# Layer 0: the logarithm at one subtracted inside the sum for dt, POOL's first-normalisation steps behind the remainder, and the second normalisation's transposes later on PE

**Trace summary.** One profiled execution on the slowest core, in us unless ns is written; L12 is line 12 of the kernel. 1 busy time (PEld: TensorE's weight loads), 2 busy tenths in 40 slices (PEclk: granted clock), 3 DMA queues, 4 the chain that ended last, 5 costly groups with the idle time before them and its releaser, 6 DMA issues. The chain is left out here.

```text
span 1714.5 us, 23835 instructions
## 1 busy us (share of the span) xinstructions
PE 1370.4 (80%) x9154; PEld 1023.5 (60%) x9154; DVE 1156.5 (67%) x1100; ACT 669.7 (39%) x1321; POOL 361.1 (21%) x351
## 2 busy tenths in 40 slices
PE   5627588887989797978892268999999999998896
PEld 1115476676767575756671245677777777676665
DVE  4559999999999999998734425646464646453432
ACT  2256354555555464634321304242424242424141
POOL 0002120404040402111002111323232323232112
PEclk9758799899989899999995668999999999999797
DMA  9431111111121121210004644343434352525110
GB/s 377 143 124 50 62 69 62 63 73 38 50 92 50 61 81 61 81 49 32 1 19 151 145 64 119 70 114 73 109 70 113 66 114 65 117 51 119 26 40 19
DMA packets 62025, 140.77 MB, mean 82 GB/s; under 512 B 14417, under 2 KB 32337, under 8 KB 53777
## 3 DMA queue, kind: packets, MB, share of 16 engines
q1 hardware_dynamic: 61968, 140.00, 28.5%
HBM read 113.76 MB, written 25.69 MB: 81 GB/s over the span
## 5 line engine op out<-in xcount | busy, mean ns | idle before, releaser
L670 DVE TENSOR_TENSOR_SCAN l_w<-l_dA,l_w 128x2048 f32<-128x2048 f32 x64 | 282.5, 4414 | 1.3 <-ACT l_dA L524 0.4
L727 PE MATMUL ys<-l_w,l_ident 128*128 128x256 f32 x1024 | 251.4, 402 | 38.0 <-DVE l_w L676 38.0
L727 PEld LDWEIGHTS ys<-l_w,l_ident 128*128 128x128 f32 x1024 | 206.1, 203 | 89.1 <-DVE l_w L676 43.2
L524 ACT ACTIVATE l_dA<-l_dt,l_A 128x255 f32<-128x255 f32 x512 | 210.5, 500 | 46.5 <-DVE l_dt L657 44.8
L743 PE MATMUL gu<-l_h2h,w 128*128 128x256 f32 (+1 forms) x704 | 190.2, 308 | 13.5 <-POOL l_h2l L504 6.9
L743 PE MATMUL gu<-l_h2l,w 128*128 128x256 f32 (+1 forms) x704 | 174.0, 285 | 0.0
L753 PE MATMUL op<-w,l_hh 128*128 128x512 f32 (+1 forms) x352 | 170.6, 614 | 0.0
L1304 DVE TENSOR_REDUCE l_nm<-l_bank 128x6 f32<-128x768 f32 x128 | 118.1, 952 | 75.2 <-PE l_bank L1399 74.8
L488 POOL TENSOR_TENSOR l_mr<-l_mv,l_minus_one 128x2 f32<-128x2 f32 x16 | 34.9, 2182 | 623.3 <-DVE l_mv L625 622.5
L743 PEld LDWEIGHTS gu<-l_h2h,w 128*128 128x128 f32 (+1 forms) x704 | 134.0, 190 | 27.1 <-issue 10.4
L676 DVE TENSOR_TENSOR l_w<-l_w,l_Cb 128x2048 f32<-128x2048 f32 x64 | 148.2, 2315 | 0.0
(11 more groups left out here) (190 smaller groups left out, 2705.9 us busy)
## 6 DMA issues: line engine op xcount, KB each, us to landing
l_Bb<-s_bc SPq DMA_DIRECT2D x16, 1024.0 KB, 4.6
l_Cb<-s_bc SPq DMA_DIRECT2D x16, 1024.0 KB, 6.8
wm<-in_wmod SPq DMA_DIRECT2D x6, 2048.0 KB, 13.5
l_Qs<-s_qk SPq DMA_DIRECT2D x96, 128.0 KB, 5.0
l_Ks<-s_qk SPq DMA_DIRECT2D x96, 128.0 KB, 7.0
raw<-in_w SPq DMA_DIRECT2D x8, 1024.0 KB, 13.0
s_qk<-l_rph SPq DMA_DIRECT2D x32, 256.0 KB, 2.2
s_qk<-l_rpl SPq DMA_DIRECT2D x32, 256.0 KB, 2.5
```

The costliest lines, as they stand in the source:

```text
L524: ins = act.activation(dA[:, s, n, 1:T], dt[:, k, 1:T], ACT.Exp, scale=A[:, k, h * NH + n:h * NH + n + 1])
L670: dve.tensor_tensor_scan(ws, dA[:, i % DR].rearrange("p n t -> p (n t)"), ws, 0.0, ALU.mult, ALU.add).then_inc(scanned.sem, 1)
L727: ins = pe.matmul(ys[:, k], ident[:], w[:, s, n], start=False, stop=(h == HALF - 1 and k % 2 == 1 and n == NH - 1), skip_group_check=True)
```

**Timings so far.**

- median of 3 runs: 1710.91 us (1709.24 to 1726.25)
- profiled execution: its own time, its span: 1716.29 us, 1714.5 us
- busy over the span: PE 80%, DVE 67%, ACT 39%, POOL 21%
- mean granted PE clock: 0.888 of full speed

**Reference program.**

```python
def _L0_attn_ref(x, A_log, D, x_proj_w, dt_proj_w, dt_proj_b):
    A = -jnp.exp(A_log)
    xp = jnp.einsum('bld,rd->blr', x, x_proj_w)
    dt_in = xp[..., :DT_RANK]
    B = xp[..., DT_RANK:DT_RANK + D_STATE]
    C = xp[..., DT_RANK + D_STATE:]
    dt = jax.nn.softplus(jnp.einsum('blr,dr->bld', dt_in, dt_proj_w) + dt_proj_b)
    dA = jnp.exp(dt[..., None] * A)
    dBx = dt[..., None] * B[:, :, None, :] * x[..., None]
...
def _L0_ffn_ref(x, Wg, Wu, Wd, ag, au, ad):
    gate = jnp.einsum('bsh,ih->bsi', x, Wg) * ag
    up = jnp.einsum('bsh,ih->bsi', x, Wu) * au
    h = jax.nn.silu(gate) * up
    out = jnp.einsum('bsi,hi->bsh', h, Wd) * ad
...
h = _layernorm(x, axis=-1) * (1 + ca) + sa
x = x + ga * _L0_attn_ref(h, ...)
h = _layernorm(x, axis=-1) * (1 + cb) + sb
x = x + gb * _L0_ffn_ref(h, ...)
```

**Patch.** The product that puts small values to zero is gone; instead the logarithm of one, as ACT computes it, is made once and subtracted in the sum for dt. POOL takes the four steps of the next batch's first normalisation at norm1, which in a body pass comes behind h2, and not at stats1. The last tiles of batch bo (inner, late + c) come ahead of norm2 on all engines, and PE's transposes of the second normalisation are a part of their own, lift, behind the last down projections and directly ahead of h2.

```diff
--- before.py
+++ after.py
@@ -290,6 +290,7 @@
         eps = sb("eps", [P, TT])
         minus_one = sb("minus_one", [P, 1])
         scrap = sb("scrap", [P, 1])
+        ln_one = sb("ln_one", [P, 1])
 
         xa = sb("xa", [P, TT, D])
         ln = xa[:].rearrange("p a (c t) -> p (a c) t", c=2)
@@ -348,7 +349,7 @@
         xp_ps, xp_ready = S("xp_ps", 1), S("xp_ready", 1)
         z_ps, z_ready = S("z_ps", 1), S("z_ready", 1)
         e_ready, u_ready = S("e_ready", 1), S("u_ready", 1)
-        l_ready, lz_ready = S("l_ready", 1), S("lz_ready", 1)
+        l_ready = S("l_ready", 1)
         c_ready, zc_ready = S("c_ready", 1), S("zc_ready", 1)
 
         dt_ready, dtx_ready = S("dt_ready", 1), S("dtx_ready", 1)
@@ -389,10 +390,10 @@
                         part("keep", bo, 0)
                     if bf is not None:
                         part("gate", bf, 0)
+                if c < 2 and bo is not None:
+                    part("inner", bo, late + c)
                 if c == 1 and bf is not None:
                     part("norm2", bf, 0)
-                if c < 2 and bo is not None:
-                    part("inner", bo, late + c)
                 if c == 2 and bo is not None:
                     part("out", bo, 0)
                 if bf is not None:
@@ -406,6 +407,7 @@
                     if c == 0:
                         part("x1", bf, 0)
                     if c == 1:
+                        part("lift", bf, 0)
                         part("h2", bf, 0)
                     for m in tiles_of[c][1]:
                         part("inner", bf, m)
@@ -495,7 +497,7 @@
                 pool.tensor_tensor(mr[:], mr[:], rs[:], ALU.mult).then_inc(mr_ready[j].sem, 1)
 
             def part(step, b, i):
-                if step == "stats1":
+                if step == "norm1":
                     rsqrt(b, 0, mv1, ve1, rs1, mr1)
                 elif step == "x1":
                     rsqrt(b, 1, mv2, ve2, rs2, mr2)
@@ -509,6 +511,7 @@
         def _(act):
             act.wait_ge(const_in.sem, 80)
             act.wait_ge(set_up.sem, 4)
+            act.activation(ln_one[:], minus_one[:], ACT.Ln, scale=-1.0).then_inc(set_up.sem, 1)
             act.activation(A[:], A[:], ACT.Exp).then_inc(a_ready.sem, 1)
             act.wait_ge(a_ready.sem, 1)
             act.mul(A[:], A[:], -1.0).then_inc(a_ready.sem, 1)
@@ -608,13 +611,13 @@
             for s in (hh_ready, scanned, w_ready, x2_ready):
                 dve.sem_inc(s.sem, s.ahead)
             dve.wait_ge(const_in.sem, 80)
-            dve.wait_ge(set_up.sem, 4)
+            dve.wait_ge(set_up.sem, 5)
 
             a0, a1 = vecs[:, 2 * KT:2 * KT + MI], vecs[:, 2 * KT + MI:2 * KT + 2 * MI]
             dve.tensor_scalar(a0, a0, 0.5, None, ALU.mult).then_inc(set_up.sem, 1)
-            dve.wait_ge(set_up.sem, 5)
+            dve.wait_ge(set_up.sem, 6)
             dve.tensor_tensor(a1, a1, a0, ALU.mult).then_inc(set_up.sem, 1)
-            dve.wait_ge(set_up.sem, 6)
+            dve.wait_ge(set_up.sem, 7)
 
             def stats(b, j, src, bn, mv):
                 for t in range(TT):
@@ -650,11 +653,10 @@
                 elif step == "dt":
 
                     wait(dve, l_ready, b, 1)
-                    dve.scalar_tensor_tensor(ln, ln, 1e-9, ln, ALU.is_gt, ALU.mult).then_inc(lz_ready.sem, 1)
-                    wait(dve, lz_ready, b, 1)
                     wait(dve, zc_ready, b, 1)
                     before(dve, dA_ready, b, CH)
-                    dve.tensor_tensor(dt[:], ln, zr[:], ALU.add).then_inc(dt_ready.sem, 1)
+                    dve.scalar_tensor_tensor(dt[:], ln, ln_one[:, 0:1], zr[:], ALU.subtract, ALU.add
+                                             ).then_inc(dt_ready.sem, 1)
                     wait(dve, dt_ready, b, 1)
                     wait(dve, h_ready, b, 1)
                     before(dve, b_ready, b, CH)
@@ -783,7 +785,7 @@
                             for k in range(KT):
                                 ins = pe.transpose(tp[:, t, k * P:(k + 1) * P], yt[:, k, t * P:(t + 1) * P], ident[:])
                         ins.then_inc(yT_ps.sem, 1)
-                    elif step == "norm2":
+                    elif step == "lift":
                         wait(pe, xn_ready[1], b, 1)
                         wait(pe, x1_ready, b, 1)
                         to_features(xr).then_inc(lnT_ps[1].sem, 1)
```

**Predicted.** DVE was taken to bound layer 0. Five loop passes +20 us, the pass ahead +6, three other removed products -3.7 and the last pass with scans some -3 summed to +20 us: 1731 us, range 1708 to 1743.

**Outcome.** Run time went up by 1.7%.

The changed kernel takes 1742.53 us in the median (1742.16 to 1744.61); the kernel before took 1710.45 us beside it. The ratio is 1.0168, with a 95% interval of 1.0109 to 1.0228: slower by about 29 us, or 32 us from the two medians.

What follows compares the result with a forecast made beforehand.

Steps and rivals of the forecast that it cites:

- sum of +20 us: Whole kernel: loop passes +20 us, the pass ahead +6, three other products -3.7, the last pass with scans some -3.
- The main cause: On ACT in a loop pass: norm1 waits for POOL's four steps behind the remainder, starting at 602.9 instead of 597.13 us.
- The length of the wait: In a loop pass: scan 3's decays, the tanh and scan 3 move by 5.8 us with norm1.
- The removed product: On DVE in layer 0: one operation of 1.22 us goes in each of eight batches, 9.7 us to be had.
- Later waits give back 0.5 us in a pass: On DVE in a loop pass: waits after the late tanh shrink, giving back perhaps 0.5 us.
- the remainder still starts where it did: On POOL in a loop pass: its input is there at about 595, so it still starts near 597.05 us.
- A loop pass was put at +4.1 us: Each of five loop passes: 5.8 us later, less 1.2 for the product and 0.5 for later waits; five passes 20 us.
- The pass ahead of the loop: The pass before the five loop passes, with no output step: put at 6 us of added time.
- the last pass with scans: There some 3 us come back, as the tanh of the last tile no longer waits behind norm2.
- The strongest way to the other side: On POOL: the remainder takes a gap before 595, norm1 isn't late, the removed products show: 1700 us; no chance of its own.

**Why the direction was right and the size too small.**

The prediction was 1731 us, slower, out of a sum of +20 us; measured were 1742.53 us, +32 us, at the upper end of its range of 1708 to 1743. The main cause is the one it named. Of the sum, the five loop passes (those in which the last tiles, the scans, the feed-forward net and the next projections of four batches run together) came out 7 us larger than put down, and the last batch cost 4.6 us that the sum did not have.

**The main cause.** POOL's four steps for the next batch's first normalisation were put behind the remainder of h2. On ACT that normalisation (norm1) stands ahead of scan 3's decays and the first tanh, and DVE, the busiest engine of layer 0, needs both. In each loop pass DVE's wait for that tanh grew from 0.69 to 6.38 us. Four kernels with the new form of dt and the last tiles ahead give the two orders:

| median us | transposes early | transposes late |
|---|---|---|
| POOL's steps ahead of the remainder | 1704.75 | 1712.43 |
| POOL's steps behind the remainder | 1734.91 | 1742.53 |

Beside the kernel with 1704.75 the kernel before took 1714.0 us, beside the others 1710.5 to 1711.0. POOL's order costs about 30 us wherever the transposes stand, the late transposes some 3 to 8 us (3 and 7 by the ratios to the kernel before, 8 by the medians). And the changed kernel with norm1 alone moved behind the decays and the tanh on ACT took 1712.74 us, the same as with POOL's steps put back: POOL's late steps cost nothing measurable once nobody on DVE's path waits for them.

**The length of the wait: right in size, the start of the chain not.** The prediction had the remainder start where it started before, and norm1, decays and tanh move by 5.8 us in a loop pass. DVE's wait grew by 5.7. But counted from DVE's output step, norm1 started 0.17 us behind it before and 6.62 after, 6.45 us later: the remainder began some 0.8 us late, and most of that shows not in the wait but in DVE's product with C, which it held for 0.7 us. That the two numbers agree so closely is in part luck.

**The removed product: right.** The trace has all eight, at 1.22 us each, 9.7 us; with the new form of dt alone the kernel took 1701.72 us against 1711.01, 9.3 us less. It was hidden here under the larger loss.

**"Later waits give back 0.5 us in a pass", and "the remainder still starts where it did": wrong, the main steps that failed.** A loop pass was put at +4.1 us. From the x1 sum (DVE's sum that ends the scan half of a batch) of batch 1 to that of batch 6, five passes, DVE took 466.9 us before and 494.7 after, 5.5 us more for each pass. Nothing was given back; DVE's other waits, nearly all for PE's down projections, in fact grew, from 2.2 to 4.8 us over the five passes, 0.5 us a pass. No run shows why they grew. The other part is that the remainder began later than supposed and ran into DVE. The prediction gave the last down projection 2 us and the transposes 1. Ahead of the last down projection PE had stood 4.48 us for DVE's last tile, and from 604.4 to 609.7 us its granted clock was 0.50, the 1.2 GHz level (busy time by stretch in the changed kernel):

```profile
604.40:609.70 5.30, 5.30 (x13) 3.13 (x14) 5.30 (x2) 0.00 (x0) 0.00 (x0) 0.50 0.00 0
```

(columns: stretch, its length, busy us of PE, PE's weight loads, DVE, ACT and POOL, then the granted clock.) The last down projection took 3.78 us where one took 1.88 from 598.04 us on, at a granted clock of 1.00; the transposes took 1.92 us where they took 1.04 at 885.31, also at 1.00. Together that is 2.8 us. So ACT's copies ended at 613.75 and not ahead of 612.98, when DVE turned to its output step; the remainder began 0.8 us behind that, and DVE's next product with C, 2.28 us otherwise, took 2.95. Growth of the wait 5.7, the held product 0.7, the later waits 0.5 and the removed product -1.2 add up to 5.7 against the 5.5 measured.

**The last batch: missed.** The prediction gave it no cost. It has no scans beside it, so the feed-forward net's first tanh waits for everything in front of it. From its x1 sum to the end of layer 0 it took 54.7 us before and 59.2 after, with 8.87 us of waiting at the first tanh where there were 1.21; against that, DVE no longer waited 3.41 us for the tanh of the previous batch's last tile (timeline of DVE, changed kernel):

```profile
896.94 0.42 DVE L690 SCALAR_TENSOR_TENSOR l_sg<-l_sg,gu 128x256 f32<-128x256 f32 x1 [8.87 <-ACT l_sg L604]
```

Before, the transposes ran at 856.9 us, ahead of the last three down projections; in the changed kernel at 885.3, behind all of them. With the transposes early again and POOL's steps still late the same wait is 4.4 us and the stretch takes 56.2 us; with both orders put back it takes 57.5, against 59.2 with POOL's steps alone put back. So the late transposes are 1.7 to 3.1 of the 4.6 us, and the rest goes in the main with the last tiles' place ahead of norm2 (with the new form of dt alone the stretch takes 55.1 us).

**The pass ahead of the loop and the last pass with scans: both over-sized, and nearly cancelling.** Ahead of the loop the wait grew by 3.7 us, not 6; in the last pass with scans 1.1 us came back, not 3. There DVE no longer waits 3.04 us for the last tile's tanh, but that wait had let POOL's last step for norm2 (the second normalisation) through. Now this step takes 2.19 us instead of 0.19, norm2 and the decays behind it on ACT come late, DVE waits 4.83 us ahead of scan 2, and the next product with B, 2.27 us otherwise, is held by the remainder (timeline of DVE, changed kernel):

```profile
807.81 4.42 DVE L672 TENSOR_TENSOR_SCAN l_w<-l_dA,l_w 128x2048 f32<-128x2048 f32 x1 [4.83 <-ACT l_dA L527]
812.16 4.38 DVE L640 TENSOR_TENSOR l_w<-l_dtx,l_Bb 128x2048 f32<-128x2048 f32 x1
```

With both orders put back DVE waits 4.82 us at the same place, so this wait comes from the last tiles' place ahead of norm2.

Over layer 0, with the x1 sums as marks, from the two profiles: -3.2 us up to batch 0, +2.5 to batch 1, +27.7 for the five loop passes, -1.1 to batch 7, +4.6 to the end: +30.5 us.

**The strongest way to the other side (1700 us): it did not come about.** It needed the remainder to be ready early and to take a gap between DVE's operations. With the transposes early again its input was there at 602.1 us, and POOL waited through two boundaries between DVE operations and ended at 611.98; so in all five loop passes. Only in the pass ahead of the loop did the remainder take such a gap, and DVE's wait for the tanh was 6.22 us there as well.

**What to carry to other kernels.**

A small step on a side engine is as urgent as the first thing behind it in the queue of the engine that consumes it: before it is moved back, read what that in-order queue holds next (here the decays of the next scan), and move the consumer back with it. A POOL step that stands long need not cost anything: before, the last of the four steps stood 8.71 us and DVE waited 0.69. Putting the remainder ahead of it gained nothing, and the displaced steps paid in full. An edit that saves time by itself should be timed by itself: here 9 us of gain went out together with some 40 us of loss.

**What the runs showed of the hardware that was not expected.**

DVE can keep POOL out for much longer than one operation while both work on SBUF. The remainder took 2.34 to 2.37 us alone or beside DVE's operations with a PSUM input, and 9.79 us when it was ready during a DVE product on SBUF followed by a scan and another product. A step of 128x2, 0.19 us elsewhere, took 8.71 us in the same place. And POOL holds DVE: the product with B that began at 812.16 us took 4.38 us, with the remainder on POOL until 814.38. The Trainium skill, page "SBUF — State Buffer", section "SBUF: two separate sides", says that a DVE instruction with two SBUF inputs and a GpSimd instruction that reads SBUF share a port pair under an exclusive lock, and that the other one is blocked fully; the trace agrees.

The same section says that whoever starts first gets the pair. Here the measurement differs: POOL's operation was ready at 602.19, while DVE's scan began at 603.18 and DVE's next product at 607.51, and both went ahead of it. It passed only when DVE turned to an operation with a PSUM input (timeline of DVE, the changed kernel with the transposes early):

```profile
603.18 4.41 DVE L672 TENSOR_TENSOR_SCAN l_w<-l_dA,l_w 128x2048 f32<-128x2048 f32 x1
607.51 2.26 DVE L640 TENSOR_TENSOR l_w<-l_dtx,l_Bb 128x2048 f32<-128x2048 f32 x1
609.70 1.22 DVE L699 TENSOR_TENSOR op<-op,l_rowG 128x1024 f32<-128x1024 f32 x1
```

It is not so at every boundary. In the kernel before, a POOL step ended with the scan that had kept it out (585.29 against 585.30 us), though DVE's next product followed directly (timelines of POOL and DVE):

```profile
581.15 4.14 POOL L488 TENSOR_TENSOR l_mr<-l_mv,l_minus_one 128x2 f32<-128x2 f32 x1
...
580.91 4.39 DVE L670 TENSOR_TENSOR_SCAN l_w<-l_dA,l_w 128x2048 f32<-128x2048 f32 x1
585.22 2.27 DVE L637 TENSOR_TENSOR l_w<-l_dtx,l_Bb 128x2048 f32<-128x2048 f32 x1
```

In these rows POOL got in at the end of a scan when it had begun to wait during that scan, and was passed over at the same boundary when it had begun to wait during the product with C ahead of it. But with the transposes early, in the pass ahead of the loop, it began to wait during such a product, at 213.50 us, and got in at the scan's end all the same. What decides is not shown.
